# Nystrom attention in a vision tower: token kernels and landmark kernel in one stage, scores in two orientations, no separate normalisation

## The diff under test

The second and third stages become one, `nystrom_kernels`. Scores of kernels 1 and 3 are computed twice: once so that VectorE can take the maximum along a row, and once transposed, which ScalarE puts through the exponential and which replaces the TensorE transposes. The negated maximum is not subtracted by VectorE: it is put into column 16 of a head's slot, transposed, and added to Q (or the landmark queries) as a channel, against a channel of ones in the keys. The sums of kernel 3 come out of its product with V, whose slots have a column of ones, and those of kernel 1 out of products with columns of ones; their reciprocals (`k1inv`) are multiplied in one stage later, at the output. Products for four heads are issued in turn, each on its own 32 rows of the array. In the projection the landmark means are taken ahead of the copies of V, each as its product is ready. The diff, cut:

```diff
--- before.py
+++ after.py
@@ -1189,19 +1189,19 @@
...
+        c.Vslots = sb("nys_Vslots", [P, NT, NH, SLOT])
+        c.k1inv = sb("nys_k1inv", [HF, 2, T])
+        c.KT = sb("nys_KT", [P, COMBOS, LM])
...
+            nystrom_kernels(c)
...
+            @block.gpsimd
+            def _(pool):
+                nc.gpsimd.memset(slot_one[:, :], 0.0).then_inc(s["marks_zero"], 1)
+                pool.wait_ge(s["marks_zero"], 1)
+                nc.gpsimd.affine_select(out=slot_one[:, :], in_=slot_one[:, :], compare_op=ALU.not_equal, fill=1.0,
+                                        base=-HD, pattern=[[-SLOT, 4]], channel_multiplier=1).then_inc(s["marked"], 1)
+                nc.gpsimd.memset(c.Vslots[:, :, :, :], 0.0).then_inc(s["v_zero"], 1)
...
+                        ins = nc.scalar.activation(c.KTok[:, m - HG, z], jobs.bank(key), ACT.Identity, bias=one[:, :])
...
+                for m in range(2 * HG):
+                    landmarks(m)
+                dve.wait_ge(s["v_cleared"], 1)
...
+                    t = key[1]
+                    dve.wait_ge(*jobs.ready(key))
+                    nc.vector.tensor_copy(c.Vslots[:, t:t + 2, :, 0:HD], jobs.bank(key)[:, 0:2 * D].rearrange(
+                        "p (t h d) -> p t h d", t=2, h=NH)).then_inc(s["vector_took"], 1)
...
+def nystrom_kernels(c):
...
+        groups = k2 + k3 + [k1[0]] + n3 + [k1[1]] + kt + [k3t[0]] + [k1[2]] + n1[0] + [k3t[1]] + [[("sums",)]] + n1[1]
+        groups += [k3t[2]] + [[("inv",)]] + n1[2] + k1t[0] + k1t[1] + [[("W", n)] for n in range(3)] + k1t[2]
+        groups += [[("su", hh, g)] for g in range(2) for hh in range(2)]
+        by_scalar = ("k2", "kt", "k3T", "k1T")
+        order = [(key, "s" if key[0] in by_scalar else "v") for group in groups for key in group]
...
+                nc.gpsimd.memset(max3[:, :, :, :, :], 0.0).then_inc(s["max_zero"], 1)
+                nc.gpsimd.memset(max1[:, :, :, :, :], 0.0).then_inc(s["max_zero"], 1)
+                nc.gpsimd.memset(head_ones[:, :], 0.0).then_inc(s["ones_zero"], 1)
+                nc.gpsimd.memset(ident_one[:, LM:LM + 1], 1.0).then_inc(s["ones_ready"], 1)
+                pool.wait_ge(s["ones_zero"], 1)
+                for half in range(2):
+                    r = slice(64 * half, 64 * half + 64)
+                    pool.wait_ge(s["ones_ready"], 1 + 2 * half)
+                    nc.gpsimd.memset(head_ones[r, HD * half:HD * half + HD], 1.0).then_inc(s["ones_ready"], 1)
+                    nc.gpsimd.tensor_copy(ident_one[r, 0:LM], c.ident[r, r]).then_inc(s["ones_ready"], 1)
...
+                nc.gpsimd.tensor_tensor(c.VT[:, :, :], K[:, :, :], c.dinv[:, :].unsqueeze(2).to_broadcast([P, COMBOS, LM]), ALU.mult)
...
+                pe.wait_ge(s["ones_ready"], 5)
...
+                            for rp in range(2):
+                                b, p = members(rp, per, group[0][2])[i]
+                                for half in range(2):
+                                    h = 2 * p + half
+                                    r = head_rows(h)
+                                    last[rp] = pe.matmul(bank[rp][64 * half:64 * half + 64, i * width:(i + 1) * width],
+                                                         c.QL[r, h // 4, b * LM:(b + 1) * LM],
+                                                         other[r, h // 4, b * width:(b + 1) * width],
+                                                         start=True, stop=True, tile_position=(SLOT * (h % 4), 64 * half))
+                    elif kind in ("k1", "k3T"):
+                        hg = group[0][1]
+                        if kind == "k3T":
+                            pe.wait_ge(*jobs.taken(("n3", hg)))
+                        rows, marks = (c.QT, c.KL) if kind == "k1" else (c.KTok, c.QL)
+                        for t in range(NT):
+                            for r in range(4):
+                                b = t // TPB
+                                last[r] = pe.matmul(bank[r][:, t * LM:(t + 1) * LM], rows[head_rows(r), hg, t * P:(t + 1) * P],
+                                                    marks[head_rows(r), hg, b * LM:(b + 1) * LM], start=True, stop=True,
+                                                    tile_position=(SLOT * r, 0))
+                    elif kind == "k1T":
...
+                        pe.wait_ge(*jobs.taken(("n1", hg, g)))
...
+                                last[r // 2] = pe.matmul(bank[r // 2][64 * half:64 * half + 64, b2 * N:(b2 + 1) * N],
+                                                         c.KL[head_rows(r), hg, b * LM:(b + 1) * LM],
+                                                         c.QT[head_rows(r), hg, b * N:(b + 1) * N], start=True, stop=True,
+                                                         tile_position=(SLOT * r, 64 * half))
+                    elif kind == "n3":
...
+                        pe.wait_ge(s["k3max_placed"], 4)
...
+                            last[0] = pe.transpose(bank[0][:, b * P:(b + 1) * P], max3[:, b, hg, :, :].rearrange("p r x -> p (r x)"),
...
+                        pe.wait_ge(*jobs.taken(("k1", hg, 3)))
...
+                            last[0] = pe.transpose(bank[0][:, i * P:(i + 1) * P],
+                                                   max1[:, 4 * g + i, hg, :, :].rearrange("p r x -> p (r x)"), c.ident[:, :])
...
+                        pe.wait_ge(*jobs.taken(("k3T", HG - 1, 3)))
+                        for i in range(8):
...
+                                last[0] = pe.matmul(bank[0][:, i * 2 * SLOT:(i + 1) * 2 * SLOT],
+                                                    k3T[:, tile, 2 * p:2 * p + 2, :].rearrange("p h l -> p (h l)"),
+                                                    c.Vslots[:, tile, 2 * p:2 * p + 2, :].rearrange("p h x -> p (h x)"),
+                                                    start=(j == 0), stop=(j == TPB - 1))
...
+                        for k in range(3):
+                            p = 3 * hh + k
+                            pe.wait_ge(*jobs.taken(("k1T", p, g)))
+                            last[0] = pe.matmul(bank[0][32 * k:32 * k + 32, :], head_ones[:, :], c.k1T[:, p, g * BANK:(g + 1) * BANK],
+                                                start=True, stop=True, tile_position=(0, 32 * k))
...
+                    elif kind == "k3T":
+                        _, hg, r = key
+                        act.wait_ge(*jobs.ready(key))
+                        last = nc.scalar.activation(k3T[:, :, 4 * hg + r, :], bank.rearrange("p (t l) -> p t l", t=NT), ACT.Exp)
+                    else:
+                        _, p, g = key
+                        act.wait_ge(*jobs.ready(key))
+                        last = nc.scalar.activation(c.k1T[:, p, g * BANK:(g + 1) * BANK], bank, ACT.Exp)
...
+                for group in k3:
+                    for key in group:
...
+                        dve.wait_ge(*jobs.ready(key))
+                        nc.vector.tensor_reduce(k3max.rearrange("p (f r) -> p f r", r=2)[:, 2 * n:2 * n + 2, rp],
+                                                jobs.bank(key).rearrange("p (f n) -> p f n", f=2), AX.X, ALU.max, negate=True
...
+                def first_max(hg):
+                    for r in range(4):
+                        key = ("k1", hg, r)
+                        dve.wait_ge(*jobs.ready(key))
+                        nc.vector.tensor_reduce(max1[:, :, hg, r, HD], jobs.bank(key).rearrange("p (t l) -> p t l", t=NT),
+                                                AX.X, ALU.max, negate=True).then_inc(s["vector_took"], 1)
...
+                def add_max(hg):
+                    for g in range(2):
+                        key = ("n1", hg, g)
+                        dve.wait_ge(*jobs.ready(key))
+                        q = c.QT[:, hg, g * BANK:(g + 1) * BANK]
+                        nc.vector.tensor_tensor(q, q, jobs.bank(key), ALU.add).then_inc(s["vector_took"], 1)
+
+                first_max(0)
+                for hg in range(HG):
+                    dve.wait_ge(*jobs.ready(("n3", hg)))
+                    q = c.QL[:, hg, :].rearrange("p (b l) -> p b l", b=B)
+                    src = jobs.bank(("n3", hg)).rearrange("p (b h l) -> p b h l", b=B, h=2)
+                    step.then(nc.vector.tensor_tensor(q, q, src[:, :, 0, :], ALU.add))
+                    nc.vector.tensor_tensor(q, q, src[:, :, 1, :], ALU.add).then_inc(s["vector_took"], 1)
...
+                nc.vector.tensor_tensor(K[:, :, :], kexp[:, :, :], kinv[:, :].unsqueeze(2).to_broadcast([P, COMBOS, LM]),
+                                        ALU.mult).then_inc(s["k2_ready"], 1)
+                first_max(1)
...
+                first_max(2)
+                add_max(0)
...
+                add_max(1)
...
+                dve.engine_nop().then_inc(s["dinv_ready"], 1)
+                add_max(2)
...
+                        step.then(nc.vector.reciprocal(k3inv[r, z], src[r, :, at + HD]))
```

(255 more changed lines are left out.)

190 lines of the change are left out of this document (18 added, 172 removed).

## The computation

```python
qkv = (x @ w_qkv).reshape(B, N, 3, H, D)
...
Q, K, V = (qkv[0] / scale, qkv[1], qkv[2])
segs = N // L
K_lm = K.reshape(B, H, L, segs, D).mean(axis=-2)
Q_lm = Q.reshape(B, H, L, segs, D).mean(axis=-2)
kernel1 = jax.nn.softmax(jnp.einsum('bhnd,bhld->bhnl', Q, K_lm), axis=-1)
kernel2 = jax.nn.softmax(jnp.einsum('bhld,bhmd->bhlm', Q_lm, K_lm), axis=-1)
kernel3 = jax.nn.softmax(jnp.einsum('bhld,bhnd->bhln', Q_lm, K), axis=-1)
SV = kernel1 @ iterative_inv(kernel2) @ (kernel3 @ V)
...
def iterative_inv(K, n_iter=6):
    I = jnp.eye(K.shape[-1], dtype=K.dtype)
    denom = jnp.max(jnp.sum(K, axis=-2), axis=-1)[..., None, None]
    V = jnp.swapaxes(K, -1, -2) / denom
    for _ in range(n_iter):
        KV = K @ V
        V = 0.25 * V @ (13.0 * I - KV @ (15.0 * I - KV @ (7.0 * I - KV)))
    return V
```

## Where the time went without the edit

| | |
|---|---|
| time, median of 3 runs | 1331.42 us (1327.24 to 1334.22) |
| profiled execution, its own time | 1336.02 us |
| its span | 1334.3 us |
| PE busy | 1044.2 us (78%) |
| DVE busy | 553.8 us (42%) |
| ACT busy | 382.2 us (29%) |
| POOL busy | 240.1 us (18%) |
| end of the last projection product | 380.6 us from the start |
| start of the second stage (token kernels) | 390.2 us |
| start of the inverse | 494.5 us |

### Profiler output for the unedited kernel

One profiled execution on the slowest core, in us unless ns is written; L12 is line 12 of the kernel. 1 busy time (PEld: TensorE's weight loads), 2 busy tenths in 40 slices (PEclk: granted clock), 3 DMA queues, 4 the chain that ended last, 5 costly groups with the idle time before them and its releaser, 6 DMA issues. The chain is left out here.

```text
span 1334.3 us, 20640 instructions
## 1 busy us (share of the span) xinstructions
PE 1044.2 (78%) x8039; PEld 820.9 (62%) x8039; DVE 553.8 (42%) x1352; ACT 382.2 (29%) x858; POOL 240.1 (18%) x257
## 2 busy tenths in 40 slices
PE   6898887998977749962999489619995898608994
PEld 6476485554645639952999354519993455508994
DVE  0574864352247675543122462431225154521223
ACT  0434534233223313220444230302222244402320
POOL 0100873331000000014222000021222000141221
PEclk9888898898976769965999699759996989658997
DMA  9400000000200000045854296034442900016443
GB/s 369 131 1 0 0 1 1 2 1 0 69 0 1 0 1 4 3 86 141 269 161 145 72 209 128 1 113 154 145 146 70 176 1 2 1 58 201 152 150 104
DMA packets 53408, 109.18 MB, mean 82 GB/s; under 512 B 6232, under 2 KB 34768, under 8 KB 53184
## 3 DMA queue, kind: packets, MB, share of 16 engines
q1 hardware_dynamic: 37232, 83.65, 22.7%
q0 software_dynamic: 5856, 13.20, 2.9%
q10 hardware_dynamic: 10224, 11.01, 2.6%
HBM read 89.51 MB, written 18.34 MB: 81 GB/s over the span
## 5 line engine op out<-in xcount | busy, mean ns | idle before, releaser
L2010 PE MATMUL psum<-moe_w,moe_hidden 128*128 128x192 f32 x552 | 99.4, 331 | 0.0
L251 PE MATMUL psum<-ident,normed 128*96 128x128 f32 (+1 forms) x168 | 36.1, 348 | 73.5 <-DVE normed L242 58.5
L2010 PEld LDWEIGHTS psum<-moe_w,moe_hidden 128*128 128x128 f32 x552 | 88.6, 190 | 2.9
L2086 DVE TENSOR_SCALAR moe_rows<-psum 128x192 f32<-128x192 f32 x46 | 16.5, 358 | 162.4 <-PE psum L2010 162.4
L1958 POOL DMA_INDIRECT returned_rows<-moe_rows,moe_goes_to x46 | 48.0, 1044 | 187.4 <-DVE moe_rows L2086 187.4
L251 PEld LDWEIGHTS psum<-ident,normed 128*96 128x96 f32 (+1 forms) x168 | 21.7, 159 | 86.0 <-DVE normed L242 45.1
L1995 PE MATMUL psum<-moe_rowsT,moe_w 128*128 128x128 f32 x552 | 72.7, 284 | 1.7 <-ACT moe_rowsT L2038 1.7
L1995 PEld LDWEIGHTS psum<-moe_rowsT,moe_w 128*128 128x128 f32 x552 | 70.7, 200 | 2.5 <-ACT moe_rowsT L2038 2.1
L2071 DVE COPY moe_w<-experts_w 128x1158 f32 (+1 forms) x46 | 35.0, 763 | 51.0 <-issue 28.4
L2057 ACT ACTIVATE moe_hidden<-psum,moe_w 128x128 f32<-128x128 f32 x138 | 38.2, 375 | 60.1 <-PE psum L2000 60.1
L1979 PE MATMUL psum<-ident,moe_rows 128*128 128x128 f32 x46 | 15.1, 328 | 48.7 <-DMA moe_rows<-block_rows 48.7
(11 more groups left out here) (479 smaller groups left out, 2350.0 us busy)
## 6 DMA issues: line engine op xcount, KB each, us to landing
moe_w<-moe_w_dram SPq DMA_DIRECT2D x46, 576.0 KB, 3.8
switch_w<-switch_w_dram SPq DMA_DIRECT2D x23, 576.0 KB, 3.7
block_rows<-zero_row SPq DMA_DIRECT2D x3, 2219.5 KB, 13.8
experts_w<-moe_w_dram SPq DMA_DIRECT2D x2, 2304.0 KB, 19.6
experts_w<-moe_w_dram SPq DMA_DIRECT2D x6, 768.0 KB, 23.4
experts_w<-switch_w_dram SPq DMA_DIRECT2D x1, 4608.0 KB, 37.3
experts_w<-switch_w_dram SPq DMA_DIRECT2D x3, 1536.0 KB, 39.1
patches<-patches_dram ACTq DMA_DIRECT2D x8, 512.0 KB, 11.5
```

Of the source, the lines that this page charges most:

```text
L251: last = pe.transpose(jobs.bank(key)[0:n, i * P:(i + 1) * P], self.XN[:, 2 * q + i, lo:lo + n], self.c.ident[:, :])
L2010: last = pe.matmul(c.bank[2 * u][:, 0:D], hid[b % 2][:, m, :], r2[b % RING2][:, m, :], start=(m == 0), stop=(m == FT - 1))
L2086: nc.vector.tensor_scalar(xs[:, b, 1:1 + D], c.bank[2 * (b % RING)][:, 0:D], 1.0, None, ALU.mult).then_inc(s["outputs_taken"], 1)
```

## Expected

No single engine full: stages run one after another, VectorE often alone. The stretch becomes 1 + 6 + 66 = 73 us, 41 less; output gives back about 1.5; 1331.4 less 40 is 1291 us, 8 times in 10 between 1272 and 1307.

## On the chip

Run time went down by 2.9%.

The kernel after takes 1293.69 us (median, 1292.31 to 1294.84) against 1332.63 us before, measured beside it: a ratio of 0.9709, interval 0.969 to 0.9729, 38.9 us less. The profiled execution took 1292.31 us with a span of 1290.6 us. The two profiles lie 43.7 us apart; about 6 us of that is in the layers ahead and behind, whose code is the same, so the account goes by the stretch of the change.

The account below looks back on a forecast made before the run.

Parts of the forecast that it names:

- The stretch from the last projection product to the inverse: Where the change acts: forecast to fall from 113.9 us to 73 us, 41 less.
- The landmark means: After the projection, 9.6 us with PE idle; taken while the projection runs, about 1 us would be left.
- 20 us of waits, most of it in kernel 3's products at the low clock: Waits put on top of VectorE's work; kernel 3's products had taken 19.1 us at a clock of 0.50.
- 46 us of work on VectorE: Merged stage: maxima 16.4 us, kernel 2 additions and maxima about 9, small steps about 8, end reciprocals 13.
- the sum: The stretch's total: 1 us left of the means, 6 for GpSimd, 66 for VectorE's work and waits, 73 us.
- GpSimd's clearing, 6 us: TensorE waits while GpSimd clears 4,608 columns: 4 us, about 6 with its small operations.
- the reciprocals, 13 us: At the very end, four reciprocals of 512 columns on VectorE, 3.2 us each, with TensorE idle.
- The output, 1.5 us given back: The output, with four scaled copies on VectorE alone, would cost about 1.5 us more.
- The way to no gain: Row tiles don't overlap, doubled scores at low clock, TensorE's chain about 110 us; time near 1333 us; same 0.03.

## Afterwards

### Why the prediction was right, and which steps of it were not

**Direction and size: right, the closeness in part luck.** 1291 us was forecast, 1293.7 measured. The stretch from the last projection product to the inverse took 113.9 us, was to become 73 us and is 77.4: 36.5 us less where 41 was forecast. The profiled executions differ by 43.7 us, of which about 6 lie in layers that the change doesn't touch.

**The main cause.** The kernel before let TensorE rest 9.6 us while VectorE made the landmark means, with the clock at half behind the rest, and then let VectorE hold TensorE through five passes over kernel 1 (maximum, shift, sum, reciprocal, product). With the means alone moved ahead of the copies of V, the kernel before falls from 1331.9 to 1311.3 us. With VectorE's passes over kernel 1 alone left out, it falls to 1310.8 us. With both, it takes 1290.9 us, 42.0 us less, and the change itself, which still normalises kernel 1, brings 38.9. So these two waits are the main cause: on balance they are worth the whole gain, and everything else that the change does (scores in two orientations, four row tiles in turn, kernel 2 merged in, sums by columns of ones, reciprocals at the end) costs about what it saves.

That is a balance of the whole; the change does not win the same microseconds in the same places. Windows of before, then of after: to the first product of kernel 1, on to the last product ahead of the inverse or of the separate stage of kernel 2, and the rest to the inverse, which is kernel 2's stage before and the reciprocals after.

```profile
380.60:412.40 31.80, 19.10 (x96) 10.85 (x96) 20.16 (x41) 13.32 (x49) 2.66 (x1) 0.56 0.00 1
412.40:468.00 55.60, 42.14 (x240) 36.49 (x240) 40.97 (x83) 16.41 (x30) 0.00 (x0) 0.73 0.00 1
468.00:494.50 26.50, 8.63 (x122) 7.92 (x122) 20.52 (x37) 2.01 (x2) 2.66 (x1) 0.66 0.00 1
```

```profile
382.90:403.20 20.30, 10.45 (x192) 7.31 (x192) 8.95 (x15) 8.50 (x49) 4.70 (x8) 0.76 0.01 2
403.20:449.80 46.60, 41.65 (x737) 35.56 (x734) 24.02 (x53) 14.20 (x28) 2.76 (x1) 0.92 0.01 2
449.80:460.30 10.50, 0.00 (x0) 0.00 (x0) 10.46 (x4) 0.00 (x0) 0.00 (x0) 0.74 0.00 0
```

The first two stretches shrink by 20.5 us although kernel 2 now runs inside them; kernel 2's own stage of 26.5 us is gone, and 10.5 us of reciprocals are new. What the merging of kernel 2 brings by itself is not shown: no run puts its stage back.

**The landmark means: mis-sized.** They were priced at the idle time of TensorE, 9.6 us of which about 1 was to be left. Moved alone they gave 20.7 us. Behind the rest TensorE's clock was granted at 0.50 (1.2 GHz), and kernel 3's products took 19.1 us; without it the clock stayed at 1.00 (2.4 GHz) and they took 9.75 us. The Trainium skill (TensorE: Matmul & The Clock Gate, Part 1: The HAM clock gate) says that throttled is the default state and that activity releases it; the trace agrees here, 0.50 behind the rest and 1.00 without it, but not with the kernel after whose scores are issued one row tile after another, where the clock fell to 0.50 while TensorE was busy 11.45 of 11.45 us. The change does not get all of this: TensorE still rests 6.6 us for GpSimd, and kernel 2's products behind that rest run at 0.50.

**20 us of waits, most of it in kernel 3's products at the low clock: wrong in place and too small.** The prediction added up 46 us of work on VectorE and 20 us of waits. The work is 43.4 us. VectorE is idle for 34 of the 77.4 us: 7.6 us at the start, which the sum had as 7, and 26.4 us behind it. Kernel 3's products took 7.9 us and made VectorE wait 3.6 us; the largest wait, 11.5 us, is for the products of kernel 3 with V, which take 10.9 us and which the prediction did not name. The rest is in hops between engines. The sum came near because work set too high took back part of the waits set too low.

**GpSimd's clearing, 6 us, and the reciprocals, 13 us: right.** TensorE waited 6.58 us at the start of the merged stage; with the wait moved to where the constants are read the kernel took 1288.0 us, 5.7 less than the change. The four reciprocals took about 3.3 us each; with copies in their place the kernel took 1284.2 us, 9.5 less. A rate drawn from 8 and 24 columns (6 ns a column) held at 512 (6.4 ns).

**The output, 1.5 us given back: wrong, and small.** From its first product to the next layer's it takes 22.1 us after and 22.0 before.

**The way to no gain was real.** As the strongest way to no gain the prediction named row tiles that don't overlap at a low clock, with a time near 1333 us. With the same products issued one row tile after another the kernel took 1342.1 us, and TensorE was busy for 108.6 us in the stretch, against the 110 us that the prediction named. In turn the doubled scores cost 12.1 us on TensorE, out of turn 61.5. The Trainium skill (TensorEngine Tiling (Array Packing), Key Properties) says that different tiles can load weights and multiply in parallel; the runs agree, 31 ns a pass of these scores in turn against about 90 ns at the same full clock.

### What to carry to other kernels

Price an idle gap of TensorE with what runs at the half clock behind it, and look for small VectorE work that can move into the busy stage ahead of it; but the clock pays only where TensorE ends the chain, as the run with GpSimd's wait moved showed, where TensorE then waited for ScalarE and the stage gained no more than the wait. When products use 32 of the 128 rows, put the row tile in the innermost loop. And a reciprocal of a wide row at the end of a stage takes 4.8 times as long as a copy (3.3 to 0.69 us): look for an order in which it runs under other work, which was not tried here.

### What the runs showed of the hardware that was not expected

- The granted clock fell to 0.50 while TensorE did not pause: with the scores issued one row tile of 32 rows after another, it went from 1.00 (5.60 of 5.60 us busy) to 0.50 (11.45 of 11.45 us busy). In turn, on four row tiles, the same products ran at 1.00.
- A pass of kernel 3 against V with 128x128 weights took 113 ns whether it had 128 columns (96 passes in 10.88 us, in the kernel before with the means early) or 64 (10.9 us in the kernel after), both at the full clock: halving the columns bought nothing. The weight loads were busy for 10.8 of the 10.9 us; that they set this price was not tried.
